# Key rotation by shuffle, group by group, in the first stage of a three-layer kernel

**Profile.** How to read it: one execution, slowest core, us unless ns; L and a number is a source line. 1 busy time by engine, 2 the same in 40 slices (tenths; PEclk the granted TensorE clock), 3 DMA queues, 4 the chain that set the end, 5 groups by cost and what they waited for, 6 DMA issues and landing times.

```text
span 1858.0 us, 25396 instructions
## 1 busy us (share of the span) xinstructions
PE 1627.6 (88%) x9532; PEld 990.2 (53%) x9532; DVE 1218.5 (66%) x2695; ACT 1079.1 (58%) x1269; POOL 678.9 (37%) x321
## 2 busy tenths in 40 slices
PE   5578888888788884799999999999988888999998
PEld 4455555555455552433444434344475556888886
DVE  5456667666667677699999899899876344222222
ACT  3356666666556655687888888888741234333332
POOL 3156656655666654599100000000030013434442
PEclk7888999999989996899999999999996789999999
DMA  4644445555444544743455445444222002434341
GB/s 156 179 125 125 125 130 156 156 170 139 125 125 125 150 147 126 174 114 91 114 126 125 114 114 131 119 114 114 69 77 76 1 1 98 136 117 133 121 129 57
DMA packets 91435, 219.40 MB, mean 118 GB/s; under 512 B 10876, under 2 KB 11132, under 8 KB 86448
## 3 DMA queue, kind: packets, MB, share of 16 engines
q1 hardware_dynamic: 90912, 216.98, 42.4%
q10 hardware_dynamic: 400, 0.79, 0.2%
HBM read 144.22 MB, written 55.65 MB: 108 GB/s over the span
## 4 chain that ended last, share of the span: by engine, by line
PE 59%; DVE 13%; issue 8%; DMA 6%; SPq 5%; ACT 5%; POOL 4%; POOLq 0%; DVEq 0%; ACTq 0%
PE PS L114 27%; PE PS L640 12%; PE PS L672 10%; DMA cs<-kr 6%; SPq L67 5%; PE PS L414 4%; DVE rel L427 4%; DVE khd L394 2%; DVE acc L663 1%; PE PS L682 1%; ACT P L646 1%; POOL kr L384 1%; POOL kr L381 1%; POOL cs L382 1%; PE PS L833 1%
## 5 line engine op out<-in xcount | busy, mean ns | idle before, releaser
L646 ACT ACTIVATE P<-PS 128x1024 f32<-128x1024 f32 x512 | 481.8, 1038 | 98.1 <-PE PS L640 80.6
L663 DVE TENSOR_TENSOR acc<-acc,P 128x2048 f32<-128x2048 f32 x216 | 507.7, 2415 | 34.3 <-ACT P L646 34.2
L427 DVE CUSTOM_DVE_ANT_0 rel<-PS,rel 128x256 f32<-128x256 f32 x1024 | 362.8, 420 | 161.7 <-PE PS L414 161.4
L420 ACT ACTIVATE rel<-PS 128x1024 f32<-128x1024 f32 x256 | 262.8, 1027 | 172.7 <-PE PS L414 167.4
L414 PE MATMUL PS<-khd,qh 32*128 32x256 f32 x2048 | 143.0, 356 | 140.5 <-DVE khd L394 108.5
L672 PE MATMUL PS<-P,qe 128*32 128x512 f32 x2048 | 258.7, 604 | 0.7 <-ACT on L677 0.7
L414 PEld LDWEIGHTS PS<-khd,qh 32*128 32x128 f32 x2048 | 87.3, 204 | 238.1 <-ACT kr L513 93.0
L114 PE MATMUL PS<-R,Wh 128*128 128x512 f32 x512 | 182.9, 441 | 9.7 <-ACT kr L513 8.7
L114 PE MATMUL PS<-Wh,R 128*128 128x512 f32 x512 | 185.3, 419 | 2.1 <-ACT cs L518 2.1
L108 POOL TENSOR_TENSOR El<-We,Eh 128x1536 fp32r<-128x1536 f32 x36 | 126.0, 3500 | 166.3 <-ACT Eh L105 166.2
L108 POOL TENSOR_TENSOR w3l<-qk,w3h 128x2048 fp32r<-128x2048 f32 x2 | 9.1, 4561 | 482.2 <-ACT w3h L105 482.2
(11 more groups left out here) (213 smaller groups left out, 2490.3 us busy)
## 6 DMA issues: line engine op xcount, KB each, us to landing
khd<-kscr SPq DMA_DIRECT2D x129, 256.0 KB, 4.0
We<-in_w_e SPq DMA_DIRECT2D x36, 768.0 KB, 5.8
y<-in_y SPq DMA_DIRECT2D x16, 1024.0 KB, 6.4
cs<-kr SPq DMA_DIRECT2D x128, 128.0 KB, 6.7
vscr<-cs SPq DMA_DIRECT2D x16, 1024.0 KB, 4.8
kscr<-khd SPq DMA_DIRECT2D x16, 1024.0 KB, 8.6
kscr<-kl SPq DMA_DIRECT2D x16, 1024.0 KB, 7.2
qe<-vscr SPq DMA_DIRECT2D x64, 256.0 KB, 4.7
```

The lines of the kernel that those rows point to most:

```text
L420: return AC.sig(nc.scalar.activation(rel[i][:, :, :, :], PS[:, 2 * b:2 * b + 2, :].rearrange("p j (t n) -> p j t n", t=2), ACT.Relu))
L427: m = DV.sig(nc.vector.tensor_tensor_reduce(out=rel[i][:, j, t, :], in0=PS[:, 2 * b + j, t * 256:(t + 1) * 256], in1=rel[i][:, j, t, :], s ...
L646: expm[s, pr] = spfree[b] = AC.sig(nc.scalar.activation(P[s % 4][:, 2 * pr:2 * pr + 2, :], PS[:, 2 * b:2 * b + 2, :], ACT.Exp, scale=SCALE))
L663: accm[s] = DV.sig(nc.vector.tensor_tensor(a[:, :, :], a[:, :, :], P[s % 4][:, :, :], ALU.add))
```

**Old kernel.**

| What | us |
|---|---|
| median of 3 runs (lowest, highest) | 1864.06 (1862.05, 1866.74) |
| profiled execution, its time | 1859.28 |
| its span in the trace | 1858.0 |
| PE busy in the span | 1627.6 (88%) |
| VectorE, ScalarE, GpSimd busy | 1218.5, 1079.1, 678.9 |
| chain of waits: share of the swap transfers `cs<-kr` | 6% |
| chain of waits: share of SyncE's queue, line 67 | 5% |
| loads of `y` for the last two chunks issued at | 570.01 and 610.6 |

**Computes.**

```python
kv = y @ W_kv + b_kv                      # y: 8192 x 512
k, v = jnp.split(kv, 2, axis=-1)          # 16 heads of 32
k = k.reshape(B, Ty, N_HEAD, HEAD_DIM).transpose(0, 2, 1, 3)
...
def rotate_half(x):
    x1, x2 = jnp.split(x, 2, axis=-1)
    return jnp.concatenate((-x2, x1), axis=-1)
...
q = x * cos + rotate_half(x) * sin        # and k the same, with the keys' positions
scores = jnp.einsum('bhqd,bhkd->bhqk', q, k) * scale
attn = jax.nn.softmax(scores, axis=-1)
out = jnp.einsum('bhqk,bhkd->bhqd', attn, v)
```

**Modification.** The half swap becomes one VectorE shuffle per group (within each 32 rows, row i takes row (i+16) mod 32), issued one unit after the group's projection. GpSimd takes the difference of the two halves of a chunk's keys right behind the rotation; before, VectorE took it. The transfers of the high and low parts get a semaphore each. The events move: the split of the next input, the high parts, the low part and the maxima stand in other slots, the maxima at 6 to 13 units after the chunk's first projection in place of 9 to 16.

```diff
         def load_cs(c):
             if c < NCH:
-                SP.wait(ropes_done.get(c - 2))
+                SP.wait(ropes.get((c - 2, 3)))
...
-        def rope(c):
-            SP.wait(kev[c], t_qrot, ropes_done.get(c - 1))
-            t_sw = swap(SP, l_sw, ks, kr[c % 2])
-            PL.wait(kev[c], csm[c])
-            cosb = cs[c % 2][:, 0, :]
-            sinb = cs[c % 2][:, 1, :]
-            PL.wait(t_sw)
-            ropes[c] = []
-            for g in range(4):
-                a = PL.sig(nc.gpsimd.tensor_tensor(kr[c % 2][:, g, :], kr[c % 2][:, g, :], cosb, ALU.mult))
-                b_ = PL.sig(nc.gpsimd.tensor_tensor(ks[:, g, :], ks[:, g, :], sinb, ALU.mult))
-                PL.wait(a, b_)
-                ropes[c].append(PL.sig(nc.gpsimd.tensor_tensor(kr[c % 2][:, g, :], kr[c % 2][:, g, :], ks[:, g, :], ALU.add)))
-            ropes_done[c] = ropes[c][3]
-            load_cs(c + 2)
+        def rope(c, g):
+
+            x, z, ct = kr[c % 2][:, g, :], ks[:, g, :], cs[c % 2]
+            DV.wait(kev[c][g], t_qrot, ropes.get((c - 1, g)))
+            m = DV.sig(nc.vector.stream_shuffle(z, x, halves))
+            PL.wait(m, csm[c])
+            a = PL.sig(nc.gpsimd.tensor_tensor(x, x, ct[:, 0, :], ALU.mult))
+            b_ = PL.sig(nc.gpsimd.tensor_tensor(z, z, ct[:, 1, :], ALU.mult))
+            PL.wait(a, b_)
+            ropes[c, g] = PL.sig(nc.gpsimd.tensor_tensor(x, x, z, ALU.add))
+            PL.wait(ropes[c, g], max_last.get(c - 2))
+            khd_m[c, g] = PL.sig(nc.gpsimd.tensor_tensor(khd[c % 2][:, g, 512:768], x[:, 0:256], x[:, 256:512], ALU.subtract))
+            if g == 3:
+                load_cs(c + 2)
 
         def key_high(c, g):
 
             x_ = khd[c % 2]
-            AC.wait(ropes[c][g], max_last.get(c - 2), kh_out.get(c - 2))
+            AC.wait(ropes[c, g], max_last.get(c - 2), kh_out.get(c - 2))
             khm[c, g] = AC.sig(nc.scalar.copy(x_[:, g, 0:512], kr[c % 2][:, g, :]))
-            DV.wait(ropes[c][g], max_last.get(c - 2))
-            khd_m[c, g] = DV.sig(nc.vector.tensor_tensor(x_[:, g, 512:768], kr[c % 2][:, g, 0:256], kr[c % 2][:, g, 256:512],
-                                                         ALU.subtract))
...
         for c in range(NCH):
             if c + 1 < NCH:
-                for k in range(4):
-                    at(8 * c + k, 4, y_high, c + 1, k)
-                at(8 * c + 3, 4, y_low, c + 1)
-            at(8 * c + 3, 11, rope, c)
+                for k, (u, m) in enumerate(((0, 9), (1, 4), (1, 9), (2, 4))):
+                    at(8 * c + u, m, y_high, c + 1, k)
+                at(8 * c + 2, 4, y_low, c + 1)
             for g in range(4):
-                at(8 * c + 8 + g, 8, key_high, c, g)
-            at(8 * c + 11, 11, key_low, c)
+                at(8 * c + g + 1, 10, rope, c, g)
+                at(8 * c + g + 5, 4, key_high, c, g)
+            at(8 * c + 8, 5, key_low, c)
             for i in range(8):
-                at(8 * c + 9 + i, 2, maxima_1, c, i)
-                at(8 * c + 9 + i, 7, maxima_2, c, i)
+                at(8 * c + 6 + i, 2, maxima_1, c, i)
+                at(8 * c + 6 + i, 7, maxima_2, c, i)
```

More of the change, by code:

```diff
@@ L330, in build @@
         l_cs = [lane(f"l_cs{i}") for i in range(2)]
-        l_sw = lane("l_sw")
         l_ko = lane("l_ko")
+        l_lo = lane("l_lo")
         l_vo = lane("l_vo")
@@ L335, in build @@
         k_use, kh_out, kl_out, v_out, khm, khd_m, kl_m = {}, {}, {}, {}, {}, {}, {}
-        kev, ropes, ropes_done = {}, {}, {}
+        kev, ropes = {}, {}
+        halves = [(i + 16) % 32 for i in range(32)]
         maxfree, cycle, half = [None] * 3, [0], {}
@@ L403, in key_low @@
             SP.wait(kl_m[c])
-            kl_out[c] = l_ko.dma(SP, kscr[:, c, 1].rearrange("g p n -> p g n"), kl[:, :, :])
+            kl_out[c] = l_lo.dma(SP, kscr[:, c, 1].rearrange("g p n -> p g n"), kl[:, :, :])
         def score_pairs(c, g, qp, which, left, right):
@@ L527, in build @@
             tick()
-        SP.wait(k_use[NCH - 1], t_qout, kl_out[NCH - 1], max_last[NCH - 2])
+        SP.wait(k_use[NCH - 1], t_qout, kh_out[NCH - 1], kl_out[NCH - 1], v_out[NCH - 1], max_last[NCH - 2])
         for i, w_ in enumerate((0, 1, 0)):
@@ L536, in build @@
         load_k(1)
-        PL.wait(max_last[NCH - 2], kl_out[NCH - 1])
+        PL.wait(max_last[NCH - 2], kh_out[NCH - 2], kl_out[NCH - 1])
         for i in range(2):
@@ L797, in build @@
         evs, hl2, rot, hi = {}, {}, {}, {}
-        halves = [(i + 16) % 32 for i in range(32)]
         def rotate(part, g):
```

**Forecast.** TensorE was taken to set the first stage's pace, 32.5 us a chunk. Savings of 90 (chunks), 12 (first chunk) and 10 (13 less 3), with 2 for stalls, were summed to 114: 1864 less 114 is 1750 us, range 1736 to 1784.

**Outcome.** Change in run time: -7.4%.

The changed kernel takes 1726.7 us (median of four, 1718.63 to 1730.86) against 1863.05 us: a ratio of 0.9261, 95% interval 0.9226 to 0.9296, or 136.4 us less. The two traced executions differ by 140.7 us in span (1858.0 and 1717.3).

The account below looks back on a forecast made before the run.

Parts of the forecast that it names:

- A chunk at 33.7 us after: First stage: a chunk, about 40.6 us before, falls to eight TensorE units, 32.5 us, plus 1.2 us allowed.
- the allowance: In each first-stage chunk: 1.2 us added for shuffles held behind GpSimd and for late groups.
- The sum of GpSimd's work: First stage: GpSimd's 24.7 us a chunk grow by four differences of 0.7 us to about 28, fitting tightly in 32.5.
- Thirteen chunks of 6.9 us: First stage: thirteen chunks save 6.9 us each, 90 us in all.
- 2 us near the end: Small stalls near the end, 2 us, taken off the predicted gain.
- TensorE's wait at 7 us a chunk: Chunk's end: TensorE waits 104.7 us in 15 chunks for the key difference, 7 us each; this should go.
- The first chunk, 12 us: Start of the first stage: the first chunk, with the longest wait of 17.4 us, saves perhaps 12 us.
- 3 for the earlier maxima: Front of the stage: three projection units grow from about 3 us to 4.06 with score blocks, costing 3 us.
- The tail, 13 us: After the projections: three fewer units of maxima run alone, at 4.39 us each, saving 13 us.
- The way to slower, 42.5 us a chunk: First stage: GpSimd stands still about 3.5 us for each of four shuffles; kernel near 1880 us; slower given 0.03.

**Why the prediction was wrong in size and right in direction.**

The forecast was 1750 us with a range from 1736 to 1784; the kernel took 1726.7, below the range. The main cause of the gain is the one that was named: TensorE no longer waits at each chunk's end for rotated keys, and a chunk fell from 40.85 to 32.44 us, the bare eight units of 4.06 us. That is 126.2 of the 139.6 us between the two traces up to the end of the stage. The sizes were off, in both directions: the terms of the forecast add up to 114 us, 92 of them in the chunks. Below, a unit is one block of twelve projection matmuls, eight to a chunk, and "unit 9" is the first score block that the kernel before has (99.9 us before, 101.5 us after).

- **A chunk at 33.7 us after: the step that failed.** It allowed 1.2 us a chunk for shuffles held behind GpSimd and for late groups. The 64 shuffles took 0.73 to 0.77 us, whether GpSimd worked or not (22 of them lay wholly inside a GpSimd instruction, 19 ran while it stood still), and the fifteen chunks have no wait of TensorE over 0.5 us before 585 us. Over fifteen chunks the allowance was 18.9 us too much. VectorE instructions that read two SBUF tiles are held: with the key differences put back on VectorE they took 0.41 us at the least, 1.00 in the median, and 4.70 once, beside a GpSimd instruction of 4.50. The shuffle reads one. The Trainium skill, "SBUF — State Buffer", section "SBUF: two separate sides", says that VectorE and GpSimd share a pair of ports, locked for a whole instruction, and that a VectorE instruction with two SBUF inputs needs it; the trace agrees, with those 4.70 us. Even so, that kernel took 1721 us, like the full change: in the chunks a held instruction cost nothing while its unit had room. The sum of GpSimd's work, forecast at about 28 us a chunk, did fit (34.8 us in 40, which is 28.2 a chunk): it idles 3.2 us a chunk waiting for the first shuffle, and TensorE does not wait for it.
- **Thirteen chunks of 6.9 us, and 2 us near the end.** The forecast put TensorE's wait at 7 us a chunk, an average that held the first chunk's 17.4 us; the fifteen waits behind it are 6.1 us on average. The sum did not use the 7 us, it went by the length of a chunk. Fifteen intervals had such a wait, not thirteen and a little, and each was 40.85 us long in place of 40.6: 11.5 and 3.8 us too little. Together with the allowance this makes 92 us forecast against 126.2 measured. Part of each wait's price is the clock behind it, which the forecast does not name: 1.67 us in the chunk looked at, at a mean granted clock of 0.69.
- **The first chunk, 12 us, less 3 for the earlier maxima.** These 9 us did not come: unit 9 came 1.6 us later than before. The swap's share was there: with only the transfers replaced by four shuffles, in the old slots, unit 9 began at 84.3 us, 15.6 earlier. The new slots took it away. The table of cosines and sines, landing at 77 us, is the next limit, and the earlier slots put ScalarE's first key copy, 12.5 us of waiting, ahead of copies that the projections need; with only the maxima back at nine units TensorE waited 7.7 and 3.9 us for such copies, and unit 9 began at 98.2 us. With the key copies in units 7 to 10, one shuffle in each of units 4 to 7 and the maxima at nine, unit 9 came at 83.0 us.
- **The tail, 13 us.** Right: 15.0 measured, and putting only the maxima back to nine units made the tail 13.2 us longer, with the chunks as they were (1732 us).
- **The way to slower, 42.5 us a chunk.** It did not come, a chunk took 32.44 us: GpSimd stands still for a shuffle once a chunk, not four times, since the others run while GpSimd is busy with earlier groups.
- **What the forecast had no step for: which part carries the gain.** Not the absence of transfers as such: with the eight transfers kept and only moved ahead of an input load and two stores in their queue, the kernel took 1789 us, more than half the gain. Nor GpSimd taking the differences: with those back on VectorE it took 1721 us. What counts is that the rotated keys are there early, that VectorE gets no more in a unit than it can take (four shuffles in one unit 1822 us, one in each of four units 1760 us), and that a result stands in its queue a unit before it is used (the shuffles one in each unit, and the key parts a unit earlier as well: 1723 us).

Not tried was the full change with its key copies later in the first chunk alone, so the 18.5 us between the starts at 101.5 and 83.0 us are not shown to be there for the taking together with the short tail.

**What to carry to other kernels.**

Where one engine sets a steady pace, price an added instruction by the room of the unit that it lands in, not by the engine's busy share: VectorE is busy 26.75 us in 40 before the change, and four shuffles and a held difference, 4.7 us together, in one unit of 4.06 still stopped TensorE for 3.0 us. For a wait at the end of a chain, look first at what stands ahead of its links in in-order queues; a reordered queue alone gave more than half of this gain. When events move earlier, check the first round by itself, where inputs that are always there later have yet to land.

**What the runs showed of the hardware that was not expected.**

A VectorE shuffle of 128x512 f32 from SBUF to SBUF took 0.71 to 0.79 us in the first stage of all six kernels that have it, beside GpSimd or not, while a VectorE difference of two SBUF tiles of 128x256, 0.41 us at the least, was held for up to 4.70 us. And a short wait was enough to lower TensorE's clock. In the kernel with four shuffles in one unit it was one of 3.0 us: the mean granted clock was 0.72 over the 6 us behind it, the second score block took 0.80 us in place of 0.51, and the two intervals between blocks were 1.46 us longer together than usual. In the kernel with one shuffle in each of four units the waits at the chunks' ends are all 1.55 or 1.56 us; behind three of the fourteen the mean granted clock was 0.65 to 0.70 over 4.5 us, behind the other eleven it was 1.00. So the same wait does not always have the same price; what decides it is not shown.
